# Row one-hots and statistics moved between VectorE and ScalarE, and empty slots that gather their own row, in a graph attention kernel

## The chip, the core and the metric

The kernel runs on one core of a Trainium2 chip. PE is TensorE, DVE is VectorE, ACT is ScalarE, POOL is GpSimd, SP is SyncE. The metric is the device time of one execution in microseconds, as the median of several runs.

## What is computed

A graph attention layer over 6250 nodes and 100000 edges, then a mixture-of-experts layer. Cut to what matters here:

```python
h = layernorm(x)                                   # (6250, 256)
feats = einsum('nf,hfo->hno', h, W)                # 4 heads of 64
z = s_self[:, src] + s_neigh[:, dst]               # one score per edge and head
e = where(z > 0, z, 0.2 * z) * edge_weight
alpha = segment_softmax(e, src)                    # over the edges of a node
out = relu(segment_sum(alpha * feats[dst], src) + bias)
x = x + out
x = x + layer_norm(moe(layernorm(x)) + layernorm(x))   # 2 experts of 8
```

The edges come in order of dst; the kernel sorts them by src. The softmax and the sums go over the edges of one source node.

## The kernel before

**Sorting the edges.** The edges are brought in order of their bucket, which is the source node divided by 32 (196 buckets), by two passes of a radix sort. Both passes work alike. Ranks are counted with compares on DVE and sums on PE; then a loop permutes records. In a step of this loop, `spread_block` on DVE (L1288 to L1302) builds for two blocks of columns: small slot marks in PSUM (L1292), one-hots of the target row of each record (L1295, 14 columns x 128 rows in loop one, 16 x 96 in loop two), and the records spread over their slots (L1300). PE multiplies them and sums (`permute`, L648 to L659, the matmuls at L656), ACT copies the sums from PSUM (`stage`, L946), and POOL scatters the two blocks with two indirect DMAs (L559 in loop one, L572 in loop two). Loop one has 56 steps, loop two 60. onehot and spread_recs have two buffers, the staged sums four. Every engine has its own program, and semaphores tie them; each engine runs its instructions in the order in which they are written. A `step(...)` of an engine issues an instruction and waits for it; `step.mark(...)` issues it and doesn't wait.

**Statistics of x.** `take_stats(n)` on ACT (L954 to L959) takes the mean and the sum of squared deviations of one of 49 tiles of 128 rows: a sum (L956), a scale to the negative mean (L957), a Square with accumulation (L958). Before the change they stand in loop one, one tile in a step, behind the copy of the step. Then ACT takes the Sqrt (L979) and DVE the reciprocal and a product (L1325, L1326), ahead of everything of pass two. `normalize` (L939) of the table stage needs their result.

**Pass two's ranking** stands between the loops: DVE, PE and ACT take turns (L1328 to L1373), ACT's last part is the copy of where2 (L986), and put2 (L1373), the rows of the scatter, ends it. DVE counts the buckets after it (L1376, 8 instructions), SP stores and loads the list, and loop two starts. **Loop two** also builds the table, a step per tile of x: normalize on ACT, transpose and projection on PE, copies on ACT, store by SP. A table row has 264 float32 numbers: features of the four heads, ones and scores.

**The slots.** After the scatter, the records lie in 976 chunks of 128 slots. Each bucket starts a new chunk, so the slots at the end of a bucket and the chunks after the last bucket have no edge. DVE takes a record apart into its column (the target node), row, and weight (L1415 to L1430), in four quarters of 256 chunks. In the 16-bit field 3 the bit MARK (0x2000) is set for every real edge, and the column is the bits under it. In a slot without an edge the field is 0, so its column is 0.

**The edge loop.** 244 groups of four chunks. POOL gathers for each chunk 128 rows of the table by the column of each slot (`gather`, L588) into a ring of six groups. It waits for PE's sums of the group that held the place before (`parts_ready`, from L785), and every three groups for the indices that ACT stages. DVE adds the scores (L1478, waits for the group's four gathers), masks (L1491), takes maxima (L1505), and adds partial sums into the buckets (L1455); PE transposes (L768, L776) and sums (L785); ACT takes the exponentials (L1043). Slots without an edge are masked out. Then nodes are scaled, and the second layer runs, bound by PE.

Of the kernel before, what the change touches and what calls it, by code (L numbers as in the profile page):

```python
# [15 lines left out]
P = 128  # L16
# [29 lines left out]
COPIES = 4  # L46
ROWS2 = 8192 + P
MARK = 0x2000
HALVES = 2
PIECES = 4  # L50
assert COLS_PAD == BLOCKS1 * BLOCK1_COLS and STEPS1 % 4 == 0 and STEPS2 % 4 == 0 and BLOCKS2 <= P
assert (P * BLOCK1_COLS + HIGHS * (BLOCK1_SLOTS - 1)) // BLOCK1_SLOTS <= P
# [51 lines left out]
def gnn_ffn(nc, x, src, dst, edge_weight, W, a_self, a_neigh, bias, Wr, br, W1, b1, W2, b2, gamma, beta, out,  # L104
            table, self_scores, sorted_edges, bucket_list):
    with ExitStack() as ctx:
        def sb(name, shape, dt=F32):
            return ctx.enter_context(nc.sbuf_tensor(name, shape, dt))

        def sem(name):  # L110
            return ctx.enter_context(nc.semaphore(name))
# [149 lines left out]

        w_prod = sb("w_prod", [P, 2, 2, D])
        squares = w_prod[:, 1, 1, :]
        w_ext = sb("w_ext", [P, 2, D + 2 * HEADS])
        stats = sb("stats", [P, TILES, 6])
        moments = sb("moments", [P, 6, TILES])
# [76 lines left out]
        moments_ready = sem("moments_ready")  # L343
        ones_set = sem("ones_set")
        spread1_built = sem("spread1_built")
        block1_summed = sem("block1_summed")
        block1_staged = sem("block1_staged")
        slots_counted = sem("slots_counted")
# [273 lines left out]
        def _(pe):  # L622
# [28 lines left out]
            def permute(s, b, cols, rows, width, built, summed, staged_by):  # L651
                pe.wait_ge(built, s + 1)
                if not isinstance(s, int) or s >= 2:
                    pe.wait_ge(staged_by, s - 1)
                for c in range(2 * cols):
                    mm = pe.matmul(bank[(2, 5)[b]][0:rows, c // cols * width:(c // cols + 1) * width],  # L656
                                   onehot[:, b, c * rows:(c + 1) * rows], spread_recs[:, b, c * width:(c + 1) * width],
                                   start=(c % cols == 0), stop=(c % cols == cols - 1), skip_group_check=True)
                mm.then_inc(summed, 1)  # L659

            def permute1(s, b):
                permute(s, b, BLOCK1_COLS, P, REC1, spread1_built, block1_summed, block1_staged)

            def permute2(s, b):
# [234 lines left out]
        def _(act):  # L899
# [48 lines left out]
            def stage1(s, r):  # L948
                stage(s, r, P, REC1, block1_summed, block1_staged, scattered1)
# [4 lines left out]
            def take_stats(n):  # L954
# [3 lines left out]
                step(act.activation(squares[:, :].unsqueeze(1), X[:, at, :], ACT.Square, bias=moments[:, 1, at],  # L958
                                    accum_out=moments[:, 3, at]))  # L959

            i_act = [0]
            act.wait_ge(parts2_cleared, 16 * COPIES)
            act.wait_ge(consts_ready, 2)
            for s in range(4):
                stage1(s, s)
            act.wait_ge(x_loaded, 32)
            act.wait_ge(nodes_cleared, 1)
            step.restart()
            with act.Fori(1, STEPS1 // 4 - 1) as i:
                i_act[0] = i  # L970
                for r in range(4):
                    stage1(4 * i + r, r)
                    take_stats(4 * i + r - 4)
                step.restart()
            for s in range(STEPS1 - 4, STEPS1):
                stage1(s, s % 4)
                if s - 4 < TILES:
                    take_stats(s - 4)
            act.activation(moments[:, 4, :], moments[:, 3, :], ACT.Sqrt, bias=eps[:, 0:1], scale=1.0 / D).then_inc(std_ready, 1)  # L979

            act.wait_ge(ranks2_summed, 2)
            act.copy(block_tot[:, :], bank[0][0:BLOCKS2, 480:496]).then_inc(block_tot_copied, 1)
# [1 line left out]
                act.copy(here.rearrange("p (m n) -> p m n", m=4), psum[:, at:at + 4, 0:4 * BLOCKS2]).then_inc(ranks2_copied, 1)  # L984
            act.wait_ge(block_rows_summed, 1)
            act.copy(where2.rearrange("p (m n) -> p m n", m=4), psum[:, 4:8, 0:4 * BLOCKS2]).then_inc(where2_copied, 1)  # L986
            def table_step(s, r):
                copy_xnT(s, r % 2)
                if not isinstance(s, int) or s + 2 < TILES:
                    normalize(s + 2, r % 2)  # L990
                stage2(s, r)
                build_table(s, r % 2, s // 2 if isinstance(s, int) else 2 * i_act[0] + r // 2)

            act.wait_ge(moments_ready, 1)
            act.wait_ge(put2_ready, 1)
            act.wait_ge(ones_set, 1)
            for n in range(2):
# [137 lines left out]
        def _(vec):  # L1135
# [149 lines left out]
            def set_iota():  # L1285
                step(vec.tensor_copy(psum_iota, iota_h[:, :]))

            def spread_block(s, b, cols, rows, slots, row, slot, recs_of, built):  # L1288
                if not isinstance(s, int) or s >= 1:
                    vec.wait_ge(built, s)  # L1290
                marks = psum_marks[:, 0:cols * slots].rearrange("p (c s) -> p c s", s=slots)
                marked = step.mark(vec.tensor_tensor(marks, slot.unsqueeze(2).broadcast_to([P, cols, slots]),  # L1292
                                                     psum_iota[:, 0:slots].unsqueeze(1).broadcast_to([P, cols, slots]),
                                                     ALU.is_equal))
                vec.tensor_tensor(onehot[:, b, 0:cols * rows].rearrange("p (c r) -> p c r", r=rows),  # L1295
                                  row.unsqueeze(2).broadcast_to([P, cols, rows]),
                                  psum_iota[:, 1:rows + 1].unsqueeze(1).broadcast_to([P, cols, rows]), ALU.is_equal)
                step.wait(marked)
                shape = [P, cols, slots, PLANES]
                vec.tensor_tensor(spread_recs[:, b, 0:cols * slots * PLANES].rearrange("p (c s k) -> p c s k", s=slots, k=PLANES),  # L1300
                                  recs_of.unsqueeze(2).broadcast_to(shape), marks.unsqueeze(3).broadcast_to(shape),
                                  ALU.mult).then_inc(built, 1)  # L1302

            def spread1(s, b):
                if not isinstance(s, int) or s >= 2:
                    vec.wait_ge(block1_summed, s - 1)
                cols = 2 * BLOCK1_COLS
                at = slice(s * cols, (s + 1) * cols) if isinstance(s, int) else bass.ds(s * cols, cols)
                spread_block(s, b, cols, P, BLOCK1_SLOTS, row1[:, at], slot1[:, at],
                             planes[:, at, :], spread1_built)  # L1310

            vec.wait_ge(parts1_cleared, 16)
            vec.wait_ge(parts2_cleared, 16 * COPIES)
            set_iota()
# [6 lines left out]
                step.restart()  # L1321


            vec.wait_ge(std_ready, 1)
            step(vec.reciprocal(moments[:, 4, :], moments[:, 4, :]))  # L1325
            vec.tensor_tensor(moments[:, 5, :], moments[:, 1, :], moments[:, 4, :], ALU.mult).then_inc(moments_ready, 1)  # L1326
            vec.wait_ge(recs_loaded, 16)
            step(vec.tensor_scalar(key2_u.rearrange("p (c b) -> p c b", b=BLOCKS2), recs_u[:, :, :, 2].rearrange("p b c -> p c b"),  # L1328
                                   9, 31, ALU.logical_shift_right, ALU.bitwise_and))
# [41 lines left out]
            step(vec.tensor_tensor(delta2[:, 0:SIZE2], where2, first2[:, 0:SIZE2], ALU.subtract))  # L1371
            chosen(sum2, picked2, first2, delta2, step2, DIGIT, BLOCKS2)
            vec.tensor_scalar(put2[:, :], sum2, pid_f[:, 0:1], None, ALU.add).then_inc(put2_ready, 1)  # L1373
            vec.wait_ge(base_read, 1)
            for j in range(8):
                step(vec.scalar_tensor_tensor(scratch[:, :], base[:, :], chunk_f[:, j:j + 1], ones[:, 0:BUCKETS],  # L1376
# [37 lines left out]
            for q in range(PIECES):  # L1414
                at = slice(q * 1024 // PIECES, (q + 1) * 1024 // PIECES)  # L1415
                vec.wait_ge(fields_copied, (q + 1) * 8 // PIECES)
                step.mark(vec.tensor_scalar(spare3_u[:, 0, at], fields_u[:, 3, at], MARK - 1, None, ALU.bitwise_and))
                step(vec.tensor_scalar(spare3_u[:, 1, at], fields_u[:, 2, at], 4, (MARK >> 4) + ROWS - 1,
                                       ALU.logical_shift_right, ALU.bitwise_and))
                step.mark(vec.tensor_copy(slot_col[:, at], spare3_u[:, 0, at]))  # L1420
                step(vec.tensor_copy(slot_row[:, at], spare3_u[:, 1, at]))
                step.mark(vec.tensor_scalar(spare3_u[:, 0, at], fields_u[:, 2, at], 12, 11, ALU.bitwise_and,
                                            ALU.logical_shift_left))
                step(vec.tensor_scalar(spare3_u[:, 1, at], fields_u[:, 2, at], 3, 13, ALU.bitwise_and,
                                       ALU.logical_shift_left))
                halves = slot_w[:, at].bitcast(U16).rearrange("p (c h) -> p c h", h=2)
                step(vec.scalar_tensor_tensor(halves[:, :, 1], fields_u[:, 1, at], 0x9FFF, spare3_u[:, 0, at],
                                              ALU.bitwise_and, ALU.bitwise_or))
                vec.scalar_tensor_tensor(halves[:, :, 0], fields_u[:, 0, at], 0x9FFF, spare3_u[:, 1, at],  # L1429
                                         ALU.bitwise_and, ALU.bitwise_or).then_inc(slots_ready, 1)  # L1430
# [135 lines left out]
            def take_stats(i, tiles):  # L1566
                vec.wait_ge(nodes_added, i + 1)
                for t in range(tiles):
                    last = vec.bn_stats(stats[:, tile_of(i, t), :].rearrange("p a s -> p (a s)"),  # L1569
                                        X[:, tile_of(i, t), :].rearrange("p a d -> p (a d)"))  # L1570
                last.then_inc(stats_done, 1)
# [152 lines left out]
```

## Time and profile before

| | us |
|---|---|
| median of 3 runs (2318.77 to 2321.10) | 2320.84 |
| profiled execution, device time | 2328.4 |
| its span in the profile | 2326.7 |
| PE busy | 1475.3 (63%) |
| DVE busy | 1516.7 (65%) |
| ACT busy | 1039.1 (45%) |
| POOL busy | 1266.5 (54%) |
| L588, the gathers: 976, busy | 937.6 |
| L559, the scatters of loop one: 112, busy | 107.4 |

Busy time counts what an engine does, not what it waits for. The span goes from the first to the last instruction of the profile. "issue" in the chain is time in which an engine waited for nothing that the profile shows. Every time below comes from this one profiled execution.

### The profile page before, as it was taken

The page shows a single profiled execution, that of the slowest core. Times are in us where ns is not written, and L with a number is a line of the kernel's source. Part 1 is how long each engine was busy: PE and PEld are TensorE (multiplying, and loading weights), DVE is VectorE, ACT ScalarE, POOL GpSimd, SP SyncE. Part 2 cuts the span into 40 slices and gives each one's busy share as a digit, 9 for nine tenths or more (in the row PEclk, how much of TensorE's full clock was granted, in tenths as well). Part 3 has the DMA queues.
Part 4 walks back from the last instruction along what each step waited for, and adds up shares of the span by engine and source line. Part 5 has one row for each costly group of instructions (what it writes and reads, how often), then busy time and mean ns, then how long its engine had stood idle before and what let it go on. Part 6 is the DMA issues. An engine that isn't in the chain of part 4 may idle for free.

```text
span 2326.7 us, 51024 instructions
## 1 busy us (share of the span) xinstructions
PE 1475.3 (63%) x14871; PEld 1093.3 (47%) x14871; DVE 1516.7 (65%) x4560; ACT 1039.1 (45%) x3912; POOL 1266.5 (54%) x1256
## 2 busy tenths in 40 slices
PE   1111236653577777677776767677755536999997
PEld 0111115442455555555555555555544413566665
DVE  7999599995566666666666666666644496344445
ACT  1244114431565656565656665665544403322231
POOL 2466018866777777777777777777765350000000
PEclk9555569985555555655555555555555555999999
DMA  7000003356444444444444444444488801000000
GB/s 235 4 6 6 18 17 47 44 38 88 106 108 108 108 107 107 107 107 107 106 108 106 108 107 107 107 108 108 107 81 78 73 1 41 9 19 18 18 18 29
DMA packets 126382, 170.09 MB, mean 73 GB/s; under 512 B 66870, under 2 KB 93322, under 8 KB 125835
## 3 DMA queue, kind: packets, MB, share of 16 engines
q0 software_dynamic: 63872, 134.39, 28.4%
q1 hardware_dynamic: 62474, 35.28, 5.9%
q8 instruction: 16, 0.26, 0.0%
q14 instruction: 20, 0.16, 0.0%
HBM read 148.83 MB, written 20.76 MB: 73 GB/s over the span
## 4 chain that ended last, share of the span: by engine, by line
issue 28%; POOL 27%; PE 19%; DVE 15%; DMA 9%; DVEq 1%; ACT 1%; POOLq 0%; SPq 0%; ACTq 0%
POOL arena L588 24%; PE psum L868 7%; PE psum L878 7%; DMA arena<-table,idx 7%; DVE arena L1300 3%; POOL parts L572 3%; DMA parts<-arena,put 1%; PE psum L785 1%; DVE psum L1292 1%; DVE mx L1505 1%; DVE arena L1455 1%; PE psum L656 1%; DVE arena L1195 1%; PE psum L641 1%; DVE stats L1569 1%
## 5 line engine op out<-in xcount | busy, mean ns | idle before, releaser
L588 POOL DMA_INDIRECT arena<-table,idx x976 | 937.6, 961 | 325.8 <-issue 287.9
L1043 ACT ACTIVATE arena<-psum,neg_max 128x128 f32<-128x128 f32 x976 | 279.0, 369 | 507.9 <-DVE mx L1520 507.9
L768 PE MATMUL psum<-ident,arena 128*128 128x128 f32 x976 | 261.6, 421 | 330.5 <-DVE arena L1491 330.3
L768 PEld LDWEIGHTS psum<-ident,arena 128*128 128x128 f32 x976 | 167.9, 210 | 425.7 <-DVE arena L1491 425.7
L1478 DVE TENSOR_TENSOR ez<-psum,arena 128x16 f32<-128x16 f32 x244 | 42.6, 175 | 453.7 <-DMA arena<-table,idx 450.4
L1455 DVE SCALAR_TENSOR_TENSOR arena<-arena,shrink,psum 128x65 f32 x976 | 272.7, 279 | 39.4 <-issue 0.9
L776 PE MATMUL psum<-ident,arena 128*128 128x128 f32 x976 | 269.4, 431 | 6.9 <-ACT arena L1043 5.8
L785 PE MATMUL psum<-arena 128*32 128x65 f32 x7808 | 262.0, 310 | 1.6 <-ACT arena L1035 1.4
L656 PE MATMUL psum<-arena 128*96 128x64 f16 (+1 forms) x1744 | 93.3, 207 | 231.7 <-DVE arena L1300 216.7
L1295 DVE TENSOR_TENSOR arena<-arena,psum 128x1536 f16<-128x1536 f32 (+3 forms) x116 | 217.6, 1876 | 0.0
L785 PEld LDWEIGHTS psum<-arena 128*32 128x32 f32 x7808 | 202.8, 164 | 30.2 <-ACT arena L1035 2.1
L572 POOL DMA_INDIRECT parts<-arena,put x120 | 170.1, 1417 | 61.0 <-issue 33.2
L776 PEld LDWEIGHTS psum<-ident,arena 128*128 128x128 f32 x976 | 173.8, 216 | 53.7 <-ACT arena L1043 45.7
L656 PEld LDWEIGHTS psum<-arena 128*96 128x96 f16 (+1 forms) x1744 | 81.1, 124 | 250.7 <-issue 125.7
L1024 ACT COPY ss_blocks<-ss_rows 32x4 f32 x976 | 182.6, 187 | 12.5 <-DVE arena L1429 3.2
L868 PE MATMUL psum<-arena 128*128 (+2 forms) x416 | 173.4, 575 | 12.9 <-DMA b_col<-in_L_ffn_b_dram 10.5
L1491 DVE TENSOR_TENSOR arena<-arena,ez 128x512 f32<-128x512 f32 x244 | 169.0, 693 | 8.4
L878 PE MATMUL psum<-arena 128*128 128x256 f32 x784 | 171.2, 379 | 0.0
L1505 DVE TENSOR_REDUCE mx<-psum 128x4 f32<-128x512 f32 x244 | 166.5, 682 | 0.0
L878 PEld LDWEIGHTS psum<-arena 128*128 128x128 f32 x784 | 148.9, 190 | 24.9 <-issue 5.3
L559 POOL DMA_INDIRECT parts<-arena,put x112 | 107.4, 959 | 90.5 <-ACT arena L946 72.9
L1035 ACT COPY arena<-psum 128x512 f32<-128x512 f32 x244 | 139.6, 572 | 3.3 <-PE psum L776 3.3
(268 smaller groups left out, 2154.0 us busy)
## 6 DMA issues: line engine op xcount, KB each, us to landing
arena<-table,idx POOLq DMA_INDIRECT x976
table<-arena SPq DMA_DIRECT2D x49, 132.0 KB
X<-in_x_dram SPq DMA_DIRECT2D x1, 6144.0 KB
out_dram<-arena SPq DMA_DIRECT2D x12, 512.0 KB, 2.9
parts<-arena SPq DMA_DIRECT2D x4, 1040.0 KB, 9.7
arena<-parts SPq DMA_DIRECT2D x16, 256.0 KB, 5.9
parts<-arena,put POOLq DMA_INDIRECT x232, 2.8
arena<-in_L_ffn_W_dram SPq DMA_DIRECT2D x4, 512.0 KB, 5.3
```

The source lines that it names most:

```text
L572: pool.indirect_dma_start(parts2[n % COPIES], bass.IndirectOffsetOnAxis(ap=put2[0:BLOCK2_ROWS, n:n + 1], axis=0), staged[0:BLOCK2_ROWS, s ...
L588: pool.indirect_dma_start(rows_ring[:, c, :], None, table, bass.IndirectOffsetOnAxis(ap=idx[:, c:c + 1], axis=0)).then_inc(rows_gathered[j ...
L656: mm = pe.matmul(bank[(2, 5)[b]][0:rows, c // cols * width:(c // cols + 1) * width], onehot[:, b, c * rows:(c + 1) * rows], spread_recs[:, ...
L768: mm = pe.transpose(bank[b][:, c * P:(c + 1) * P], scores[:, b, c * P:(c + 1) * P], ident[:, :])
L776: mm = pe.transpose(bank[2 + b][:, c * P:(c + 1) * P], probsT[:, b, c * P:(c + 1) * P], ident[:, :])
L785: mm = pe.matmul(bank[4 + b][h * ROWS:(h + 1) * ROWS, c * (F_OUT + 1):(c + 1) * (F_OUT + 1)], probs[:, b, c * P + h * ROWS:c * P + (h + 1) ...
L868: mm = pe.matmul(bank[f % 4][:, 0:n], w1[:, f // 4, k, (f % 4) * P:(f % 4 + 1) * P], hnT[:, k, at], start=(k == 0), stop=(k == 1))
L878: mm = pe.matmul(bank[4 + t % 2][:, 0:D], hidden[:, b, f, t * P:(t + 1) * P], w2[:, f // 4, f % 4, :], start=(f == 0), stop=(f == 7))
L1043: e = act.activation(probsT[:, b, c * P:(c + 1) * P], bank[b][:, c * P:(c + 1) * P], ACT.Exp, bias=neg_max[:, GROUP * j + 1 + c:GROUP * j ...
L1295: vec.tensor_tensor(onehot[:, b, 0:cols * rows].rearrange("p (c r) -> p c r", r=rows), row.unsqueeze(2).broadcast_to([P, cols, rows]), psu ...
L1455: ins = vec.scalar_tensor_tensor(here, here, shrink[:, j % 3, c:c + 1], bank[4 + j % 2][:, c * (F_OUT + 1):(c + 1) * (F_OUT + 1)].unsqueez ...
L1505: settled = step.mark(vec.tensor_reduce(least, bank[1 - b][:, :].rearrange("p (c e) -> p c e", c=GROUP), AX_X, ALU.max, negate=True))
```

## The change

Three things. (1) In loop one DVE builds 11 of the 14 row one-hots of a step. ACT builds the last 3, in `mark_rows`: with the number act_rows = -row - 1 from DVE (one instruction for all steps), three Abs activations give the distance of 0 to 127 from the row, and one Relu of 1 - distance over the three turns it into one-hots. PE waits for both. ACT builds the marks of step s + 1 ahead of the copy of step s. (2) The statistics leave loop one: 16 tiles come ahead of it, once x has landed, and 33 behind ACT's copies of the second ranking. The Sqrt follows them, and DVE's reciprocal and product move behind put2. ACT's waits for x, the cleared tail of x and the constants move ahead of the loop. (3) A slot without an edge gets the column of its partition: field 3 under MARK gives 1 times the partition number, an edge gives 0, and this is added to the column. So an empty chunk gathers rows 0 to 127 of the table once each.

```diff
@@ constants and tiles
+ACT_COLS = 3
+EARLY_TILES = 16
...
+        act_rows = sb("act_rows", [P, STEPS1, ACT_COLS])
+        distance = arena[:, at_slots + 3584:at_slots + 3584 + ACT_COLS * P // 2].bitcast(F16).rearrange("p (c r) -> p c r", r=P)
@@ PE
             def permute1(s, b):
+                pe.wait_ge(act_marks_built, s + 1)
                 permute(s, b, BLOCK1_COLS, P, REC1, spread1_built, block1_summed, block1_staged)
@@ ACT
+            def mark_rows(s, b):
+                if not isinstance(s, int) or s >= 2:
+                    act.wait_ge(block1_summed, s - 1)
+                at = slice(s, s + 1) if isinstance(s, int) else bass.ds(s, 1)
+                for c in range(ACT_COLS):
+                    far = step.mark(act.activation(distance[:, c, :], iota_f[:, :], ACT.Abs, scale=-1.0,
+                                                   bias=act_rows[:, at, c]))
+                step.wait(far)
+                first = (2 * BLOCK1_COLS - ACT_COLS) * P
+                step(act.activation(onehot[:, b, first:first + ACT_COLS * P].rearrange("p (c r) -> p c r", r=P),
+                                    distance[:, :, :], ACT.Relu, scale=-1.0, bias=ones[:, 0:1]))
+                act.sem_inc(act_marks_built, 1)
+
             i_act = [0]
+            act.wait_ge(consts_ready, 13)
+            act.wait_ge(nodes_cleared, 1)
+            act.wait_ge(x_loaded, 32)
+            for n in range(EARLY_TILES):
+                take_stats(n)
+            act.wait_ge(act_rows_ready, 1)
             act.wait_ge(parts2_cleared, 16 * COPIES)
-            act.wait_ge(consts_ready, 2)
+            mark_rows(0, 0)
             for s in range(4):
+                mark_rows(s + 1, (s + 1) % 2)
                 stage1(s, s)
-            act.wait_ge(x_loaded, 32)
-            act.wait_ge(nodes_cleared, 1)
             step.restart()
             with act.Fori(1, STEPS1 // 4 - 1) as i:
                 i_act[0] = i
                 for r in range(4):
+                    mark_rows(4 * i + r + 1, (r + 1) % 2)
                     stage1(4 * i + r, r)
-                    take_stats(4 * i + r - 4)
                 step.restart()
             for s in range(STEPS1 - 4, STEPS1):
+                if s + 1 < STEPS1:
+                    mark_rows(s + 1, (s + 1) % 2)
                 stage1(s, s % 4)
-                if s - 4 < TILES:
-                    take_stats(s - 4)
-            act.activation(moments[:, 4, :], moments[:, 3, :], ACT.Sqrt, ...).then_inc(std_ready, 1)
...
             act.copy(where2...).then_inc(where2_copied, 1)
+            for n in range(EARLY_TILES, TILES):
+                take_stats(n)
+            act.activation(moments[:, 4, :], moments[:, 3, :], ACT.Sqrt, ...).then_inc(std_ready, 1)
+            act.wait_ge(moments_ready, 1)
...
-            act.wait_ge(moments_ready, 1)
             act.wait_ge(put2_ready, 1)
@@ DVE
             def spread_block(..., built, by_act=0):
...
-                vec.tensor_tensor(onehot[:, b, 0:cols * rows]...
+                own = cols - by_act
+                vec.tensor_tensor(onehot[:, b, 0:own * rows]...
...
+            vec.tensor_scalar(act_rows[:, :, :], row1...[:, :, 2 * BLOCK1_COLS - ACT_COLS:],
+                              -1.0, None, ALU.add).then_inc(act_rows_ready, 1)
             vec.wait_ge(parts1_cleared, 16)
...
-            vec.wait_ge(std_ready, 1)
-            step(vec.reciprocal(moments[:, 4, :], moments[:, 4, :]))
-            vec.tensor_tensor(moments[:, 5, :], ..., ALU.mult).then_inc(moments_ready, 1)
             vec.wait_ge(recs_loaded, 16)
...
             vec.tensor_scalar(put2[:, :], sum2, pid_f[:, 0:1], None, ALU.add).then_inc(put2_ready, 1)
+            vec.wait_ge(std_ready, 1)
+            step(vec.reciprocal(moments[:, 4, :], moments[:, 4, :]))
+            vec.tensor_tensor(moments[:, 5, :], ..., ALU.mult).then_inc(moments_ready, 1)
             vec.wait_ge(base_read, 1)
...
-                step.mark(vec.tensor_copy(slot_col[:, at], spare3_u[:, 0, at]))
+                step.mark(vec.tensor_scalar(fields_u[:, 3, at], fields_u[:, 3, at], float(MARK), pid_f[:, 0:1], ALU.is_lt, ALU.mult))
                 step(vec.tensor_copy(slot_row[:, at], spare3_u[:, 1, at]))
+                step(vec.tensor_tensor(slot_col[:, at], spare3_u[:, 0, at], fields_u[:, 3, at], ALU.add))
```

## Rows read from the trace of the kernel before

**Rows 1.** Stages of the span: busy us (x instructions) of each engine, PE clock, DMA share, GB/s.

```profile
core 0: us, PE busy (x) PEld busy (x) DVE busy (x) ACT busy (x) POOL busy (x), PEclk, DMA share, GB/s
45.00:60.00 15.00, 7.32 (x26) 3.41 (x26) 11.24 (x11) 3.05 (x25) 0.00 (x0) 0.94 0.00 0
...
92.00:232.00 140.00, 26.55 (x672) 21.58 (x672) 131.08 (x144) 69.39 (x288) 91.68 (x97) 0.50 0.05 6
...
1000.00:1400.00 400.00, 287.56 (x3397) 224.18 (x3397) 253.42 (x1043) 240.89 (x977) 303.51 (x317) 0.54 0.42 107
...
1700.00:1760.00 60.00, 33.59 (x387) 26.29 (x387) 27.95 (x113) 27.41 (x111) 39.16 (x41) 0.50 0.85 79
```

**Rows 2.** Page, the chain that ended last, shares of the span.

```profile
by line: issue 27.7%; POOL arena L588 24.2%; PE psum L868 7.3%; PE psum L878 7.1%; DMA arena<-table,idx 6.9%; DVE arena L1300 3.1%; POOL parts L572 2.8%; DMA parts<-arena,put 1.2%; PE psum L785 1.1%; DVE psum L1292 1.1%; DVE mx L1505 0.9%; 
```

**Rows 3.** Timeline of loops one and two: start us, us, engine, line, operation.

```profile
84.56 0.96 POOL L559 DMA_INDIRECT parts<-arena,put  x1 [0.30 <-issue]
...
150.73 2.01 DVE L1295 TENSOR_TENSOR arena<-arena,psum 128x1792 f16<-128x1792 f32 x1
...
338.11 1.75 DVE L1295 TENSOR_TENSOR arena<-arena,psum 128x1536 f16<-128x1536 f16 x1
```

**Rows 4.** The scatters of loop one.

```profile
L559 POOL DMA_INDIRECT parts<-arena,put x112: 952/957/1179, 79.3 to 240.4; - x112
```

**Rows 5.** Timeline of the edge loop, ACT: 128-wide activations with a bias pointer.

```profile
1636.23 0.40 ACT L1028 ACTIVATE arena<-in_bucket,masked 128x128 f32<-128x128 bf16 x1
...
1639.06 1.14 ACT L1043 ACTIVATE arena<-psum,neg_max 128x128 f32<-128x128 f32 x4 [1.96 <-DVE mx L1520]
```

**Rows 6.** Timeline: ACT's sums and tiles of statistics, a table load, DVE's product.

```profile
47.72 0.24 ACT L916 ACTIVATE w_prod<-w_prod 128x64 f32<-128x64 f32 x1
...
151.10 0.42 ACT L956 ACTIVATE X<-X  x1
...
152.48 0.19 ACT L958 ACTIVATION_READ_ACCUMULATOR w_prod<-X,moments  x1
...
230.07 0.42 ACT L956 ACTIVATE X<-X 128x256 f32<-128x256 f32 x1
...
231.26 0.19 ACT L958 ACTIVATION_READ_ACCUMULATOR w_prod<-X,moments 128x1 f32 x1
...
238.85 1.28 ACT L979 ACT_TABLE_LOAD   x1
...
240.14 0.34 ACT L979 ACTIVATE moments<-moments,eps 128x49 f32<-128x49 f32 x1
...
241.01 0.21 DVE L1326 TENSOR_TENSOR moments<-moments 128x49 f32<-128x49 f32 x1
```

**Rows 7.** Timeline: where ACT waits ahead of loop one and in the second ranking.

```profile
78.14 0.21 ACT L946 CAST arena<-psum 128x64 f16<-128x64 f32 x1 [30.09 <-PE psum L656]
...
280.99 1.76 ACT L986 CAST arena<-psum 128x1920 int32<-128x1920 f32 x1 [10.15 <-PE psum L711]
...
330.40 0.41 DVE L1376 SCALAR_TENSOR_TENSOR scratch<-base,chunk_f,ones 128x196 f32<-128x196 f32 x1
...
331.19 1.09 ACT L939 ACTIVATE arena<-X,moments 128x256 f32<-128x256 f32 x2 [48.45 <-POOL arena L563]
```

**Rows 8.** The gathers up to 1698.6 us and after it: count, ns, first and last start.

```profile
L588 POOL DMA_INDIRECT arena<-table,idx x888: 949/953/1465, 577.6 to 1698.6; - x178
...
L588 POOL DMA_INDIRECT arena<-table,idx x87: 947/953/1388, 1701.1 to 1839.1; - x87
...
  PE psum L785: 28.7, 16
```

**Rows 9.** Timeline: from a group's last gather to its scores, middle and end.

```profile
1639.05 0.95 POOL L588 DMA_INDIRECT arena<-table,idx  x1 [0.30 <-issue]
...
1641.83 0.17 DVE L1478 TENSOR_TENSOR ez<-psum,arena 128x16 f32<-128x16 f32 x1 [2.80 <-DMA arena<-table,idx]
...
1857.10 0.17 DVE L1478 TENSOR_TENSOR ez<-psum,arena 128x16 f32<-128x16 f32 x1 [3.50 <-DMA arena<-table,idx]
```

## What I expected before the change was run

> **What bounds the kernel now.** I first cut the span into its stages [rows 1] and then read the chain that ended last [rows 2]. Three stages matter here.
>
> Loop one (92 to 232 us): DVE is busy for 131 of 140 us, POOL for 92, ACT for 69, PE for 27. A DVE step is mostly one compare over 14 one-hots, 2.01 us [rows 3]. POOL's 112 scatters start between 79.3 and 240.4 [rows 4]: less the last step's own second scatter (1.26), 159.8 us for 55 steps, 2.91 each. POOL could do better: a scatter takes 0.96 and leaves a gap of 0.30 when nothing is awaited, so two take 2.52. DVE bounds loop one, and POOL stands 0.39 us a step behind.
>
> The edge loop: POOL issues one gather every 1.26 us and leads the chain with 24.2% [rows 2]. Up to 1698.6 there are 888 gathers with 887 steps of 1.264 us. The last 87 start between 1701.1 and 1839.1, and POOL waited 28.7 us for PE's L785, which frees ring slots [rows 8]. The windows say why: at 1000 to 1400 the 16 DMA engines are 42% busy and move 107 GB/s; at 1700 to 1760 they are 85% busy and move only 79 [rows 1]. A row is 264 numbers, 1056 bytes, so a row costs 0.42 x 16 / 101 per us = 0.066 engine-us in the middle and 0.85 x 16 / 75 = 0.18 there. Counting the buckets of src from the inputs gives 879 chunks with edges; the other 97 of 976 are empty, and every slot of theirs gathers row 0. The 880th gather starts near 577.6 + 879 x 1.264 = 1689, where the rate falls. My reading: many reads of one row are three times dearer than reads of scattered rows, the DMA engines bound the last 97 chunks, and a queue of them is left: the last ez (L1478) starts at 1857.10, 18.0 us after the last gather's start, where one in the middle starts 2.8 us after it [rows 9].
>
> **The change part by part.** The sum is made against the profiled execution, span 2326.7 us and 2328.4 with what surrounds it. The median is 2320.84, 7.6 lower; I carry the same difference in us over to it.
>
> *Row one-hots.* DVE's compare goes from 1792 to 1408 elements. The same line took 2.01 for 1792 and 1.75 for 1536 [rows 3], 1.02 ns an element, so 0.39 goes and DVE's step becomes 2.52. POOL's two scatters are 2.52 too, so a lack on DVE is at once a lack on POOL. I take 2.53: 55 x (2.906 - 2.53) = **-20.7**. More than -21.3 isn't there, since POOL holds; 0 is the other end, if something else binds.
>
> ACT gets, per step, three Abs of 128 with a bias pointer and one Relu of 384, and a wait between. Four 128-wide activations with a bias pointer took 1.14 [rows 5], so three take 0.9. The Relu: 128 wide with a pointer is 0.40; 256 against 64 elements is 0.42 against 0.24, so 0.94 ns an element [rows 5, 6], 0.40 + 256 x 0.94 ns = 0.64. With the stage copy (0.21) [rows 7] and waits of 0.3 (three of them made a tile 0.19 longer in a loop [rows 6]) the ACT step is 2.1, under 2.53. The Trainium skill, "ScalarE: Activation LUTs", section "Rules for kernel authors", speaks against this: relu and its like belong on VectorE, up to three times faster an element. The rows agree, 1.5 us on ACT for 0.39 on DVE; by the rule the 20.7 would stay on DVE, but it doesn't ask who waits. ACT was half idle.
>
> PE has a new wait, act_marks_built, and behind it are the block sums, ACT's copy and POOL's scatter. mark_rows(s+1) stands before the copy of step s, so the marks are a step ahead, and the copy is late only if ACT's step passes 2.53.
>
> act_rows is one DVE instruction of 168 elements ahead of the loop, on the path: DVE's product of 49 elements takes 0.21 [rows 6], and 119 more at 1.02 ns make **+0.3**.
>
> *Early statistics, 16 tiles.* A tile unrolled took 230.07 to 231.45, with its gap 1.42 [rows 6]. 16 take 22.7, two mark_rows 3.3: 26 us, and ACT waited 30.1 ahead of its first stage copy [rows 7]. X has landed by 45 us, since no DMA moves from 45 to 60 [rows 1]. **0**; with 1.6 a tile it is 28.9, still 0; without this cover it would be 22.7.
>
> *Late statistics, 33 tiles.* They fill ACT's wait of 48.4 us [rows 7] to the last microsecond. The where2 copy ends at 282.75; 33 x 1.42 = 46.9 brings 329.6, the table load and the Sqrt 1.29 + 0.34 more, 331.2, and DVE's reciprocal and product 0.74 [rows 6, 7]: 332.0. These two now stand on DVE after put2 and ahead of the bucket counts, the bucket list that SP stores and loads, and the first one-hots of loop two. DVE stood there at 330.40: **+1.6** for all that follows, since loop two's first scatter waits for those one-hots. At least +0.7, the two instructions alone; at most, with the loop's 1.6 a tile and 0.1 between, 33 x 1.7 = 56.1, **+10.8**. What they leave in loop one frees only ACT. Their old place after it was covered by the scatters' landing.
>
> Of the Sqrt's table the row says 1.28, and the Sqrt starts 1.29 after the load [rows 6]. The Trainium skill, "ScalarE: Activation LUTs", section "What ACT_TABLE_LOAD costs", adds a drain of about 1.38 us to each switch; by it the +1.6 would be +3.0. The trace doesn't show the drain.
>
> *Slots.* Per quarter one 256-element DVE instruction more, and a scalar compare for a cast; the first quarter stands ahead of the gathers: **+0.4**, the 0.21 of 49 elements and 207 more, between 0.2 and 0.8. The other three quarters lie beside the first gathers. Empty slots then read rows 0 to 127 once each. For the last 97 chunks to be POOL-bound, 128 rows must cost less than 1.258 us on 16 engines, 0.157 engine-us a row; the middle's scattered rows, which include 12512 empty slots in 879 chunks, cost 0.066. So even a fourth of the way back suffices. The last gather then starts at 1698.6 + 88 x 1.258 = 1809.3, 29.8 earlier, and the last ez 2.8 to 3.0 after it, 15.0 more: **-44.8**. One end is 0 (128 neighbouring rows as dear as one), the other 5.6 more (888 gathers at 1.258 instead of 1.264, if row 0 caused that too). I take the near end, for 128 addresses are like scattered ones, not like one.
>
> Everything behind moves as it is. Sum: -20.7 + 0.3 + 1.6 + 0.4 - 44.8 = **-63.2**: span 2263.5, execution 2265.2, median 2257.6.
>
> **The rivals.**
> *ACT binds loop one, or the late statistics overrun.* For it: ACT has 0.4 us a step to spare, and 48.4 against 48.5. At 2.72 a step 10 us of the 20.7 go; at 1.7 a tile 9.2. Against it: both prices are rows of the same shape. 2258 to 2277.
> *Row 0 isn't the cause, or neighbouring rows are as dear.* No row of this trace gathers neighbouring rows indirectly. The change would then not do what it says for the gathers: -18.4, 2302. With half the relief in cost per row (0.12) POOL still binds, so there is little between.
> *Slower: Abs and Relu each load a table in every step.* ACT's step would be 2.1 + 2 x 1.29 = 4.7, 1.8 over today's, +98 instead of -20.7: +56, 2376. It decides from a step of 2.91 + 42.7 / 55 = 3.7 on; one load a step (3.4) doesn't reach it. Against it: loop one runs Copy, Identity and Square with no load between, and Sqrt's stands alone [rows 6]. No Abs or Relu is in the trace. The Trainium skill, "ScalarE: Activation LUTs", section "Table sets: the hidden batching unit", says that relu, abs, copy and identity are in every set; no run here shows it yet.
>
> **How the numbers follow.** Forecast 0.70; overruns 0.15; the tail not or only partly relieved 0.11; slower 0.03; 0.01 near zero. Within 0.2% (4.6 us) is what a measurement can't tell from no change. The range runs from 2249 (5.6 more, and 3 of small things) to 2277 (overruns), and leaves the unrelieved tail and the slower case out. Faster 0.96, same 0.01, slower 0.03.
>
> **What would show it.** Scatter pairs every 2.53 us with gaps of 0.30 on POOL; L1295 at 1.62; ACT under 2.3 a step and one table load, the Sqrt's, near 330 less 20; the bucket counts 1.6 later after put2; DMA at 42% and 107 GB/s up to the last gather, POOL's wait for L785 gone there, and the last ez 3 us after it. Wrong would be: a DMA share over 60% in the last 97 chunks, table loads in loop one, or scatter pairs over 2.7.

## The result and the profile after

The change took the kernel from 2320.95 us (4 runs) to 2255.84 (4 runs, 2254.55 to 2260.0): a ratio of 0.9725, with a 95% interval of 0.9708 to 0.9742. The forecast was 2257.6, in a range of 2249 to 2277. The profiled execution took 2254.76, with a span of 2253.0.

The stages, as [rows 1] shows them of before, with loop one as 92 to 214 us since it ends earlier (columns as there):

```profile
core 0: us, PE busy (x) PEld busy (x) DVE busy (x) ACT busy (x) POOL busy (x), PEclk, DMA share, GB/s
92.00:214.00 122.00, 26.13 (x672) 21.81 (x672) 112.97 (x146) 83.77 (x240) 92.57 (x97) 0.50 0.06 7
1000.00:1400.00 400.00, 289.72 (x3404) 225.76 (x3404) 255.06 (x1048) 241.04 (x980) 303.07 (x319) 0.53 0.39 108
1700.00:1760.00 60.00, 42.13 (x516) 32.84 (x516) 38.04 (x156) 36.04 (x148) 45.37 (x49) 0.59 0.39 107
```

In loop one DVE is down from 94% to 93% busy and POOL up from 65% to 76%, ACT from 50% to 69%. In the last chunks of the edge loop (1700 to 1760) the DMA engines are back at 39% busy and 107 GB/s, as in the middle of the loop. They were at 85% and 79.

The scatters of loop one, where [rows 4] had 79.3 to 240.4, and the waits of that stretch, longest first in total (engine, line, what it waited for: us in total, times, longest):

```profile
L564 POOL DMA_INDIRECT parts<-arena,put x112: 954/958/1182, 78.0 to 218.4; - x112
```

```profile
ACT arena L952 <- PE psum L661: 37.8, 55, 2.1
POOL parts L564 <- ACT arena L952: 34.6, 1, 34.6
POOL parts L564 <- issue: 33.8, 111, 0.3
```

The same wait in the kernel before:

```profile
POOL parts L559 <- ACT arena L946: 72.9, 54, 35.9
```

POOL waits for ACT once, for the first scatter. After that its 111 gaps are 0.30 each. It waited for ACT 54 times before. The loop takes 140.4 us where it took 161.1.

A step of it in the timeline (columns as in [rows 3]):

```profile
151.50 0.96 POOL L564 DMA_INDIRECT parts<-arena,put  x1 [0.30 <-issue]
...
151.77 1.61 DVE L1323 TENSOR_TENSOR arena<-arena,psum 128x1408 f16<-128x1408 f32 x1
152.26 0.21 ACT L952 CAST arena<-psum 128x64 f16<-128x64 f32 x1 [0.96 <-PE psum L661]
152.38 0.98 ACT L972 ACTIVATE arena<-iota_f,act_rows 128x128 f16<-128x128 f32 x3
152.76 0.95 POOL L564 DMA_INDIRECT parts<-arena,put  x1 [0.30 <-issue]
...
153.40 0.61 ACT L976 ACTIVATE arena<-arena,ones 128x384 f16<-128x384 f16 x1
...
154.02 0.96 POOL L564 DMA_INDIRECT parts<-arena,put  x1 [0.30 <-issue]
...
154.59 0.21 ACT L952 CAST arena<-psum 128x64 f16<-128x64 f32 x1 [0.58 <-PE psum L661]
```

DVE's compare is 1.61 for 1408 elements, from 2.01. ACT's copy of a step at 152.26 is followed by three Abs (0.98) and a Relu (0.61), done at 154.01, and the copy of the next step at 154.59 still has to wait for PE. POOL's scatters follow each other every 1.26.

Ahead of loop one and behind the second ranking (as [rows 6, 7] of before):

```profile
70.26 0.19 ACT L964 ACTIVATION_READ_ACCUMULATOR w_prod<-X,moments 128x1 f32 x1
...
73.08 0.25 DVE L1340 TENSOR_SCALAR act_rows<-arena 128x168 f32<-128x168 f16 x1
...
73.42 0.98 ACT L972 ACTIVATE arena<-iota_f,act_rows 128x128 f16<-128x128 f32 x3 [2.97 <-issue]
```

```profile
306.70 0.19 ACT L964 ACTIVATION_READ_ACCUMULATOR w_prod<-X,moments 128x1 f32 x1
306.90 1.28 ACT L1012 ACT_TABLE_LOAD   x1
307.62 0.28 DVE L1400 TENSOR_SCALAR put<-arena,pid_f 128x120 int32<-128x120 f32 x1
...
308.20 0.34 ACT L1012 ACTIVATE moments<-moments,eps 128x49 f32<-128x49 f32 x1
308.56 0.47 DVE L1402 RECIPROCAL moments<-moments 128x49 f32<-128x49 f32 x1 [0.67 <-ACT moments L1012]
309.06 0.21 DVE L1403 TENSOR_TENSOR moments<-moments 128x49 f32<-128x49 f32 x1
309.19 0.41 DVE L1406 SCALAR_TENSOR_TENSOR scratch<-base,chunk_f,ones 128x196 f32<-128x196 f32 x1
```

The sixteenth early tile ends at 70.45, act_rows at 73.33: three us to spare. put2 starts at 307.62 and ends at 307.90, but DVE waits for the Sqrt until 308.56, and the bucket counts start 1.57 us after put2's start instead of 0.20. The table load is 1.28 again, and the Sqrt starts 1.30 after its start.

The gathers and the scores (as [rows 8, 9]):

```profile
L593 POOL DMA_INDIRECT arena<-table,idx x976: 949/953/1281, 554.7 to 1782.2; - x196
its engine sat idle before it (us, times) until:
  issue: 283.1, 929
  PE psum L791: 13.7, 45
```

```profile
L1509 DVE TENSOR_TENSOR ez<-psum,arena x244: 174/175/177, 564.7 to 1785.0; 128x16 f32<-128x16 f32 x122
```

The last ez (the scores of a group) starts at 1785.0, 2.8 us after the last gather's start. Before it was 18.0.

### The profile page after: what moved, and what is told of

Read it like the earlier page. It is cut to its first block, busy times and chain, and to the rows that moved or that the text cites. A ratio compares the mean times of both kernels' runs of the same rounds, so it can differ in the third digit from the quotient of the medians.

```text
span 2253.0 us, 51290 instructions
## 1 busy us (share of the span) xinstructions
PE 1472.3 (65%) x14871; PEld 1092.2 (48%) x14871; DVE 1495.8 (66%) x4565; ACT 1126.0 (50%) x4136; POOL 1260.3 (56%) x1256
## 4 chain that ended last, share of the span: by engine, by line
POOL 32%; issue 26%; PE 19%; DVE 12%; DMA 6%; ACT 3%; DVEq 1%; SPq 0%; POOLq 0%; ACTq 0%
POOL arena L593 24%; PE psum L874 7%; PE psum L884 7%; POOL parts L564 5%; DMA arena<-table,idx 5%; POOL parts L577 3%; DVE arena L1328 2%; PE psum L791 2%; DVE mx L1536 1%; DVE arena L1486 1%; ACT w_prod L964 1%; DMA parts<-arena,put 1%; PE psum L661 1%; ACT X L962 1%; DVE stats L1600 1%
## 5 line engine op out<-in xcount | busy, mean ns | idle before, releaser
L791 PEld LDWEIGHTS psum<-arena 128*32 128x32 f32 x7808 | 201.6, 163 | 29.9 <-ACT arena L1062 2.1
L782 PEld LDWEIGHTS psum<-ident,arena 128*128 128x128 f32 x976 | 174.6, 217 | 55.2 <-ACT arena L1070 45.5
L1323 DVE TENSOR_TENSOR arena<-arena,psum 128x1536 f16<-128x1536 f32 (+3 forms) x116 | 195.3, 1683 | 0.0
L874 PE MATMUL psum<-arena 128*128 (+2 forms) x416 | 172.5, 573 | 12.9 <-DMA b_col<-in_L_ffn_b_dram 10.5
```

Source lines behind the costliest of these rows:

```text
L782: mm = pe.transpose(bank[2 + b][:, c * P:(c + 1) * P], probsT[:, b, c * P:(c + 1) * P], ident[:, :])
L791: mm = pe.matmul(bank[4 + b][h * ROWS:(h + 1) * ROWS, c * (F_OUT + 1):(c + 1) * (F_OUT + 1)], probs[:, b, c * P + h * ROWS:c * P + (h + 1) ...
L874: mm = pe.matmul(bank[f % 4][:, 0:n], w1[:, f // 4, k, (f % 4) * P:(f % 4 + 1) * P], hnT[:, k, at], start=(k == 0), stop=(k == 1))
L1323: vec.tensor_tensor(onehot[:, b, 0:own * rows].rearrange("p (c r) -> p c r", r=rows), row[:, 0:own].unsqueeze(2).broadcast_to([P, own, rows]),
```

## The experiments

Two things have to be known to read the times. The kernel before took 2320.95, 2322.27, 2328.14 (one run) and 2327.36 us in the four sets of runs, so a time is set against the kernel before of its own set, and small differences are read by stages. And the first profiled execution of before was 7.6 us over the median of its runs. Times in the tables are us.

**The kernel before once more.**

> The kernel before once more, to see how much of a profiled execution's time is chance: the first one was 7.6 us over the median. Expected within 3 us of 2321, and the difference to the first trace in the wait ahead of the scatters at 508 to 528 us or in the last 97 chunks. Rival: the profile itself costs 7 us, and this one is 2328 too.

It took 2320.52, span 2318.8. So the profile itself doesn't cost 7 us, and the first one was slow by chance. By stages, from the first and last start of each group:

| | before, first | before, again | after |
|---|---|---|---|
| first scatter of loop one | 79.3 | 78.4 | 78.0 |
| loop one, first to last scatter | 161.1 | 161.1 | 140.4 |
| last scatter to first of loop two | 100.0 | 99.5 | 100.8 |
| loop two, first to last scatter | 220.4 | 218.7 | 218.4 |
| to the first gather | 16.8 | 17.2 | 17.1 |
| first to last gather | 1261.5 | 1257.8 | 1227.5 |
| to the last ez | 18.0 | 17.3 | 2.8 |
| to the end of the span | 469.6 | 468.8 | 468.0 |

Against the second execution the parts make -0.4 - 20.7 + 1.3 - 0.3 - 0.1 - 30.3 - 14.5 - 0.8 = -65.8, which is the difference of the medians (65.1) to 1 us. Of the 8 us by which the first trace was slower, 3.7 lie in the gathers, and all of them behind the 888th: the first 888 take 1121.0 us in one trace and 1121.1 in the other, the rest 140.5 and 136.7. POOL's wait at 508 to 528 is 14.1 us long in the first and 12.9 in the second. So my guess holds for some 5.6 of the 8, with the 0.7 up to the last ez; the rest is spread.

**Empty slots gather row 0 again.**

```diff
-                step.mark(vec.tensor_scalar(fields_u[:, 3, at], fields_u[:, 3, at], float(MARK), pid_f[:, 0:1], ALU.is_lt, ALU.mult))
+                step.mark(vec.tensor_copy(slot_col[:, at], spare3_u[:, 0, at]))
                 step(vec.tensor_copy(slot_row[:, at], spare3_u[:, 1, at]))
-                step(vec.tensor_tensor(slot_col[:, at], spare3_u[:, 0, at], fields_u[:, 3, at], ALU.add))
```

> The change without its third part: slots without an edge gather row 0 again. Theory (reads of one row are dear for the DMA engines): the last 97 chunks are bound by DMA again, DMA share about 0.9 there, last ez 18 us after the last gather's start, and the gathers before them go back from 1.259 to 1.264 us a step. Time: after + 44 to 49 us, 2300 to 2305. Rival (the gather stage was slow for another reason, such as the moment at which loop one ended): no more than 5 us over after.

2301.69, ratio to before 0.9913 (0.9896 to 0.9930), 45.9 over after, which comes from another set. Its windows in the middle and in the last chunks:

```profile
1000.00:1400.00 400.00, 291.14 (x3431) 227.31 (x3431) 252.59 (x1040) 241.19 (x981) 303.42 (x317) 0.52 0.40 107
1700.00:1760.00 60.00, 34.07 (x401) 26.61 (x393) 28.75 (x118) 28.19 (x116) 38.27 (x38) 0.50 0.84 81
```

84% busy and 81 GB/s are back, and so is the late ez, 16.9 us after the last gather. Loop one keeps its 140.4. Its gathers from the 888th on, and those of after:

```profile
L593 POOL DMA_INDIRECT arena<-table,idx x89: 948/954/1420, 1675.4 to 1812.3; - x89
```

```profile
L593 POOL DMA_INDIRECT arena<-table,idx x89: 949/953/1038, 1671.4 to 1782.2; - x89
```

136.9 us against 110.8. The first 888 take 1121.1 and 1116.7: the chunks with edges have empty slots too.

**The slots alone,** the same three lines put into the kernel before.

> The kernel before with the third part alone. Theory: the parts add up, before - 44 to 49 us, 2272 to 2277, and loop one keeps its 2.91 us a step. Rival (the parts share a gain): less than 40 us.

2276.73, ratio 0.9807 (0.9791 to 0.9823), 45.5 under before. Loop one takes its 161.1. The parts add up: 45.5 + 20.6 (before against the kernel with row 0, same set) = 66.1, and together they gave 65.1.

**All row one-hots on DVE,** the statistics where the change has them.

```diff
-ACT_COLS = 3
+ACT_COLS = 0
...
-                pe.wait_ge(act_marks_built, s + 1)
...
-            mark_rows(0, 0)
...
-                    mark_rows(4 * i + r + 1, (r + 1) % 2)
                     stage1(4 * i + r, r)
```

> The change with all 14 row one-hots on DVE; the statistics stay where the change put them. Theory: loop one goes back to 2.91 us a step, scatters 159.8 + 1.26 us apart; time after + 20 to 21 us, 2276. Rival (moving the statistics out of ACT's part of loop one was what made the step shorter): no more than 5 us over after, step under 2.6.

2277.89, ratio 0.9809 (0.9793 to 0.9826); loop one 161.1. The rival is out: with ACT nearly idle there (8.8 us of 122) the loop is as slow as with the statistics in it. This kernel and the one with the slots alone differ by the statistics alone, and their medians differ by 1.2 us, to the disadvantage of moving them; that is within the scatter of the runs, but the way from loop one's last scatter to loop two's first is 99.1 us in the trace with the slots alone and 100.6 in this one, and the table above has 1.3 more for after too. What the move gives is room on ACT. No run keeps the statistics in the loop beside the one-hots. An estimate: ACT was busy for 69.4 of 140 us, 1.44 a step, and the one-hots add 0.98 + 0.61, which makes 3.0, over POOL's 2.53.

**Which rows are dear?** In these the number that an empty slot gets is another one:

```diff
+            step(vec.tensor_scalar(empty_i[:, :], pid_i[:, :], 5, None, ALU.arith_shift_right))
+            step(vec.tensor_copy(empty_f[:, :], empty_i[:, :]))
...
-                ... float(MARK), pid_f[:, 0:1], ALU.is_lt, ALU.mult))
+                ... float(MARK), empty_f[:, 0:1], ALU.is_lt, ALU.mult))
```

with a shift of 5 (four rows), 3 (16 rows) or 6 (two rows), or, in place of the two lines, a memset to 3000 or the partition number times 48.

> Every empty slot gathers row 3000 instead of row 0. Theory (one address read by all engines): as dear as row 0, 2298 to 2304, DMA share about 0.9 in the last 97 chunks, last ez 17 to 18 us after the last gather's start. Rival (row 0, the start of the table, is special): as after, 2256.

> Every empty slot gathers the row of its partition number times 48: 128 rows spread over the whole table. Theory (distinct rows are enough): as after, within 3 us, DMA share 0.38 to 0.40 in the last 97 chunks. Rival (neighbouring rows share a part of memory and cost more than scattered ones): share lower than after's by 0.03 or more.

> As the kernel with four rows, but divided by 8: 16 rows, 8 slots each. Theory: share 0.4 to 0.5 and time as after, within 4 us, for a row must cost 0.157 engine-us before POOL stops being the bound. Rival (neighbouring slots with one row hurt each other): share 0.7 or more.

> Empty slots gather the partition number divided by 32, four rows in all, 32 slots each. Theory (the DMA engines meet at one address, and the fewer rows, the more): between one row and 128 rows, DMA share in the last 97 chunks 0.5 to 0.8, time 2256 to 2285. Rival (only the number 1 is bad): share 0.39, time as after, within 3 us. Rival (neighbouring slots of one DMA hurt each other, however many rows there are in all): share 0.9, 2300.

> Empty slots gather the partition number divided by 64: two rows, 64 slots each. Theory as it stands after the four-row kernel (one address gives at most some 75 to 80 row reads per us, and POOL asks for 101): two rows give 150, enough; DMA share 0.35 to 0.45 in the last 97 chunks, time as the four-row kernel. Rival (a read of a shared row gets dearer with the number of engines on it, threshold between two and four rows): share over 0.5, or a last ez later than 4 us after the last gather's start.

After has four runs in its set, the kernel with row 0 four too; each of the others is a single run, so their times tell 2260 from 2310, but not 2260 from 2264.

| rows that empty slots gather | time | before in its set | DMA share, GB/s at 1700 to 1760 | last ez after last gather |
|---|---|---|---|---|
| 0 (part three undone) | 2301.69 | 2322.27 | 0.84, 81 | 16.9 |
| 3000 | 2311.69 | 2328.14 | 0.81, 79 | 19.0 |
| two | 2264.02 | 2327.36 | 0.39, 105 | 3.6 |
| four | 2260.97 | 2328.14 | 0.34, 107 | 3.0 |
| 16 | 2259.84 | 2328.14 | 0.37, 108 | 2.9 |
| 128, spread by 48 | 2261.19 | 2328.14 | 0.39, 107 | 2.9 |
| 128 neighbours (after) | 2255.84 | 2320.95 | 0.39, 107 | 2.8 |

The windows of the kernels with row 3000, four rows and two rows, each in its own fence:

```profile
1700.00:1760.00 60.00, 32.18 (x382) 25.07 (x375) 27.79 (x113) 27.32 (x111) 37.27 (x38) 0.50 0.81 79
```

```profile
1700.00:1760.00 60.00, 41.74 (x500) 32.29 (x500) 38.20 (x158) 35.63 (x146) 45.65 (x48) 0.59 0.34 107
```

```profile
1700.00:1760.00 60.00, 42.97 (x503) 33.47 (x496) 37.13 (x152) 35.83 (x147) 45.84 (x47) 0.51 0.39 105
```

The kernel with row 3000 again, later in its last chunks:

```profile
1800.00:1820.00 20.00, 11.15 (x129) 8.75 (x129) 9.24 (x38) 9.21 (x37) 11.09 (x13) 0.50 1.00 80
```

The last gathers of the kernels with two rows and with four:

```profile
L595 POOL DMA_INDIRECT arena<-table,idx x95: 949/954/1302, 1669.2 to 1790.5; - x95
```

```profile
L595 POOL DMA_INDIRECT arena<-table,idx x95: 949/953/1088, 1669.8 to 1788.4; - x95
```

The kernel with row 3000 came out over its 2298 to 2304, in a set in which the kernel before was 6 us slower too; it is one run, and its windows and its late ez carry the verdict. Row 0 isn't special, and neighbouring rows are no dearer than spread ones. But my theory that sharing makes a row gradually dearer missed: four rows with 32 slots each cost less DMA time than 128 rows, 34% against 39%, and 16 rows 37% where I expected 40 to 50. What fits is a ceiling for one address: with one row the engines deliver 79 to 81 GB/s, 75 to 77 reads of 1056 bytes per us, whatever the row; POOL asks for 128 per 1.26 us, nearly 102. So the 0.18 engine-us a row of the prediction isn't a price of the row but includes waiting: with row 3000 the share goes from 0.81 to 1.00 in these chunks, and the rate stays at 78 to 81 GB/s. The kernel with two rows was run to test the ceiling. It is out of the congestion, with a share of 0.39, and the ez comes 3.6 us after the gather. It isn't quite free, though the ceiling alone would allow two rows some 150 reads per us: its last 95 gathers are 1.290 us apart, the four-row kernel's last 95 are 1.262. How a read's cost goes between one row and four stays open, as does what in the memory sets the ceiling.

**Who holds loop one now?** ACT_COLS = 4 instead of 3, nothing else.

> ACT builds four row one-hots of 14 instead of three. Theory (POOL's two scatters, 2.52 us, hold loop one now): DVE's step shrinks by 0.13 more to 2.39, and the time doesn't move, within 1.5 us of after, provided ACT's step of four Abs and a Relu of 512 stays under 2.53; from the rows of after it is 1.9 busy and 0.3 of waits. Rival (DVE still holds it): 7 us faster. Rival (ACT takes over): 3 to 10 us slower, with POOL waiting for the stage copy.

Loop one takes 140.4 us, the same, though DVE's compare is down to 1.48 us. The time is 2260.08, ratio 0.9706 (0.9689 to 0.9722), which overlaps with after's 0.9725 (0.9708 to 0.9742); it is 4.2 us over after, in a set in which the kernel before was 6.4 slower too. Where the time goes in the loop (line, engine, operation, shapes, count, busy, mean ns, idle before):

```profile
L564 POOL DMA_INDIRECT parts<-arena,put x98 | 93.9, 958 | 29.9 <-issue 27.4 <-ACT arena L952 2.4
L1323 DVE TENSOR_TENSOR arena<-arena,psum 128x1280 f16<-128x1280 f32 x49 | 72.5, 1480 | 0.0
L972 ACT ACTIVATE arena<-iota_f,act_rows 128x128 f16<-128x128 f32 x192 | 61.3, 390 | 4.2 <-PE psum L661 3.0 <-issue 1.2
L976 ACT ACTIVATE arena<-arena,ones 128x512 f16<-128x512 f16 x49 | 35.3, 721 | 1.6
```

POOL has 29.9 us of gaps for 98 scatters, 0.30 each, with 2.4 us of them put down to ACT. ACT is 85% busy here (104 of 122 us). So POOL holds the loop at two scatters a step, 2.52. ACT is the next in line: PE's wait ends on ACT's marks in 46 of the 56 steps here, and a fifth column would probably be too much for it, which no run shows.

**How long are the covers of the statistics?** EARLY_TILES = 18 and 26 instead of 16.

> 18 tiles of statistics ahead of loop one instead of 16, 31 behind the ranking. Theory: the late part ends 2.8 us earlier and DVE no longer waits for the Sqrt after put2, which gains the 0.7 us that the profile of after shows there; the early part ends at 73.3, just when act_rows is there, so loop one starts as before. Total -0.7 us, under what the runs can tell; the profile must show it between put2 and the first bucket count. Rival (the two early tiles delay loop one): first scatter 1 us or more later and no gain.

> 26 tiles ahead of loop one. Theory (the cover ahead of loop one is 26 us long, the statistics 1.41 a tile): ACT is done with them at 84.6 instead of 70.5, mark_rows(0) and (1) and the first stage copy come about 11 us later than in after, the late side gains 0.7: +10 us, 2266. Rival (loop one catches up, since POOL could run faster than DVE at its start): +5 us or less.

With 18 the time is 2258.62, ratio 0.9701 (0.9684 to 0.9717), not to be told from after's 0.9725. In its timeline the wait is gone:

```profile
304.56 1.28 ACT L1012 ACT_TABLE_LOAD   x1
305.86 0.34 ACT L1012 ACTIVATE moments<-moments,eps 128x49 f32<-128x49 f32 x1
308.06 0.28 DVE L1400 TENSOR_SCALAR put<-arena,pid_f 128x120 int32<-128x120 f32 x1
308.26 0.46 DVE L1402 RECIPROCAL moments<-moments 128x49 f32<-128x49 f32 x1
...
308.75 0.21 DVE L1403 TENSOR_TENSOR moments<-moments 128x49 f32<-128x49 f32 x1
308.88 0.41 DVE L1406 SCALAR_TENSOR_TENSOR scratch<-base,chunk_f,ones 128x196 f32<-128x196 f32 x1
```

The Sqrt is done at 306.20, before put2, and the bucket counts start 0.82 after it instead of 1.57. From loop one's last scatter to loop two's first it is 100.1 us instead of 100.8. The first scatter is at 78.5 instead of 78.0; it lies between 78.0 and 79.6 in the traces with 16 tiles. So the 0.7 is read from this one stage, and no total shows it. With 26 the time is 2270.01, 11.4 over the kernel with 18 in the same set; 10 over after were expected. POOL's first scatter waits for ACT, and PE for ACT's first marks:

```profile
POOL parts L564 <- ACT arena L952: 45.8, 1, 45.8
PE psum L661 <- ACTq L978: 24.2, 4, 20.2
```

45.8 us, 11.2 more than in after; the first scatter is at 89.1. Loop one then takes 140.4 again, so nothing is caught up.

## Why the prediction was right

*Row one-hots, -20.7.* Measured -20.7, 161.1 to 140.4. Both halves of the step held: DVE's compare shrank by 0.40 (0.39), and POOL's two scatters were the floor, which the kernel with four columns confirms. ACT's price was right too: three Abs 0.98 (0.9), Relu 0.61 (0.64), and ACT is busy for 1.74 of 2.53 us a step.

*act_rows, +0.3.* It took 0.25, and the next instruction started 0.17 after its start. The first scatter came no later for it: 78.0, as in the kernel with the slots alone. The early statistics cost nothing: an early or late tile took 1.41 (1.42), and the cover was as long as said. The kernel with 26 shows what lies beyond it.

*Late statistics, +1.6.* DVE started its counts 1.37 later after put2. The way from loop one to loop two grew by 1.3 against the second execution of before, and the two kernels that differ by the statistics differ by 1.2 in the medians and by 1.5 in this stage. The place was the right one: the 33 tiles, the load and the Sqrt fitted into ACT's 48.4 us of waiting but for 0.6: the Sqrt ends at 308.54, put2 at 307.90. The drain that the Trainium skill adds to a table load ("ScalarE: Activation LUTs", section "What ACT_TABLE_LOAD costs") doesn't show: the Sqrt starts 1.30 us after the start of the load of 1.28, and the load starts 0.01 us after the end of the last tile.

*Slots, +0.4.* The first gather's indices are copied 2.78 us after the quarter's first DVE instruction (550.76 to 553.54), 2.32 before: +0.46. The stage it lies in, from loop two's last scatter to the first gather, took 17.1, and 16.8 and 17.2 in the two executions of before, so as a total it is within chance.

*Gathers, -44.8.* Against the first trace it was -34.0 in the gathers and -15.2 at their end, -49.2. Against the kernel with row 0 it was -30.5 and -14.1, -44.6, and the medians say 45.9 (across two sets) and 45.5 (in one). The near end was the right one to take. That the total is met to 0.2 is luck in part. The forecast was 29.8 behind the 888th gather, 15.0 at the end and nothing for the first 888. Against the kernel with row 0 these were 26.1, 14.1 and 4.4: the first trace had a slower tail than the executions after it, and the first 888 gathers made up for that. The step was also wrong in its model of the cost: I had a price per row of 0.18 engine-us that the sharing of a row sets, where the runs fit a ceiling of 75 to 77 reads per us on one address. So the 5.6 us more that I kept for the range (888 x 0.006 is 5.3) are there in part. Gathers that start between 600 and 1640, where nearly every chunk has edges, first in the kernel with row 0, then in after:

```profile
L593 POOL DMA_INDIRECT arena<-table,idx x825: 949/954/1387, 599.9 to 1639.5; - x165
```

```profile
L593 POOL DMA_INDIRECT arena<-table,idx x828: 949/953/1207, 599.7 to 1640.0; - x166
```

1039.6 us / 824 = 1.2617 and 1040.3 / 827 = 1.2579 a gather, 3.3 us over the 879 gathers with edges. The four traces with one shared row have 823 to 825 gathers in that stretch, the ten others 826 to 828.

*The sum.* -63.2 was forecast from the first execution's span; it was -73.7 there, and -65.8 from the second. The difference of 8 lies in how slow the first execution was, not in a term. The 2.6 between -63.2 and -65.8 are small parts: 0.7 at the start, 0.3 to loop two, 0.3 in it, 0.5 to the first gather and 0.8 behind the last ez. Carrying the 7.6 us over to the median as a constant was not sound, for 4.4 of them lay in the last gathers and up to the last ez, where the change takes them away; that the median was met to 1.8 us is luck in that part.

*The rivals.* ACT didn't bind, and the statistics cost 1.4, not 10.8. Abs and Relu loaded no table: loop one has none, and the only loads up to 400 us are the first one, at 0.82, and the Sqrt's, at 306.90. So the case slower than before is out. The Trainium skill, "ScalarE: Activation LUTs", section "Table sets: the hidden batching unit", has relu, abs, copy and identity in every set; the trace agrees for the table that was active in loop one. (The other part of that case, slower from 3.7 us a step on, was worked out with 42.7 for the remaining terms; they add up to 42.5, which changes nothing.)

## What to carry to other kernels

Padding that reads one address isn't free: when idle lanes of a gather all point at row 0, a stretch with many of them can run at the pace of that address. An index made of the lane number cost 0.46 us ahead of the gathers here and gave 45. Before moving work from the engine that bounds a loop, look at what stands next: here POOL was 0.39 us a step behind, and that was all that could be gained; a fourth column gave nothing. Work that is moved into another engine's wait should be added up against it with its table load; here two tiles fewer behind the ranking left DVE nothing to wait for.

## What the runs showed of the hardware

One row of 1056 bytes, read over and over through the 16 DMA engines, came at 79 to 81 GB/s (75 to 77 reads per us), row 0 and row 3000 alike. Two rows came at 105 GB/s, four at 107, which is what POOL's 1.26 us per gather asks for; four rows took less DMA time (34% busy) than 128 (39%). The engines show such a ceiling as busy time, 81 to 88% at 1700 to 1760 and up to 100% later at the same rate, so that the share looks like work. It also reaches POOL: in the four traces with one shared row a gather took POOL 961 to 964 ns on average, with two rows 959, in the nine others 954 to 956.
